# A graph network with edge stages 2 and 3 reordered: messages prepared tile by tile, fourteen row groups squared first

## The chip, the cores and the metric

The kernel runs on one core of a Trainium2 chip. The metric is the device time of one execution in microseconds (us). The engines are TensorE (PE in the profile, with its weight loads as PEld), VectorE (DVE), ScalarE (ACT), GpSimd (POOL) and SyncE (SP). SP issues nearly all plain transfers from one queue that runs in program order; POOL issues the indirect transfers, the gathers and scatters of single rows.

## What is computed

Three rounds of a graph network on 50000 nodes of 128 features with 12500 edges sorted by destination, and then one linear aggregation. Everything is fp32. The core of the reference:

```python
for l in range(3):
    msg = relu(h[src] + edge_attr)
    agg = segment_sum(msg, dst, num_segments=n)
    z = (1.0 + eps[l]) * h + agg
    u = z @ W1[l] + b1[l]
    u = gamma[l] * (u - u.mean(0)) * rsqrt(u.var(0) + 1e-5) + beta[l]
    h = relu(relu(u) @ W2[l] + b2[l])
    h_list.append(h)
x2 = layernorm(x + concat(h_list) @ lin_w + lin_b)
h = x2 @ W.T
out = layernorm(x2 + segment_sum(h[src], dst, n) + h)
```

## The kernel before

Nodes are handled in 98 groups of 512 rows (a tile of 128 partitions by 4 rows by 128 features, 256 KB), edges in 98 tiles of 128. A layer l (0 to 2 in the code, stages 1 to 3 in the text) has an edge stage and a dense stage. The mean and variance for the batch norm come from sums, so the edge stage must see all groups and all edges before the dense stage can start.

**Edge stage, TensorE.** For each tile t, `sum_tile` multiplies the messages by an equality matrix and so sums edges with the same destination (L946); `cross_tile` three tiles later multiplies totals by mixed rows (L951); and for each group g, `gram_sums` multiplies the group's rows by themselves and adds to one bank (L901, "squaring a group", 4 matmuls that the profile counts as 8). Before, one loop over steps s does `gram_sums(s)` and, six steps behind (LEAD), `sum_tile(s - 6)`. So six groups are squared ahead of the first sum, and each tile then has one group beside it.

**Messages.** The edge tiles lie in 17 chunks of 2, 5, then twelve times 7, then 4, 2, 1 tiles (SIZES, STARTS). Three pairs of buffers (`got` for gathered source rows, `ea` for edge features) hold a chunk each. For a chunk, POOL gathers source rows tile by tile (`gather_src`, L454), SP loads the edge features (`load_ea`, L293), DVE adds the two over the whole chunk (`add_edge_attr`, L642), and ACT applies relu over the whole chunk (`relu_msg`, L1106), both issued two tiles ahead of the chunk's first sum. `inject` (L655, DVE) then carries the running total from tile to tile: it waits for `tile_sum` of tile t and for `msg_up`, and the next sum waits for it. ACT copies totals (`copy_total`, L1116), DVE makes the new rows and the mix (`add_total` L666 or L664 in stage 1, `make_mix` L671).

**SP's order in edge stages 2 and 3.** SP first waits until all rows of the layer are stored, then loads five groups of h rows (`load_h`, L274, six `xg` buffers; each load waits for the squaring six groups back), the weights, three chunks of edge features, and then one group per step. At a chunk's first tile t it issues `load_ea` for two chunks on, which waits for `tile_sum` to reach t, that is for the sum of tile t - 1. SP runs five steps ahead of TensorE's squaring and so eleven tiles ahead of its sums in this order.

**End of an edge stage.** POOL finishes the gathers, then scatters the updated rows into z (`put_rows`, L492) chunk by chunk of 7 tiles. `gather_src` of chunk c waits for the add of chunk c - 3 (`msg_add`). The first loads of z for the dense stage (L322) wait for as many scattered chunks as touch their rows; since destinations crowd at low numbers, that is three chunks for the first pair of groups. In stage 1 the scatters also wait until all scaled rows of z are stored. Meanwhile PE, DVE and ACT compute the batch norm.

**Stage 1** has more work in each step: x is transposed (L917), multiplied by the first part of lin_w (L926), scaled and stored (L627, L633), with two gathers per tile on POOL.

**Dense stages** are TensorE-bound loops over 98 groups (L970, L978, L984, L992, and L1003 in the last).

Of the kernel before, what the change touches and what calls it, by code (L numbers as in the profile page):

```python
# [7 lines left out]
ALU = mybir.AluOpType  # L8
# [21 lines left out]
XS = 6  # L30
OS = 4
ZS = 4
TS = 6
LEAD = 6
OPEN = 6
TILE_LAG = 8
RING_X2 = 6
# [26 lines left out]
def tiles_through(n):  # L64

    return n // NSC * TILES + STARTS[n % NSC] + SIZES[n % NSC]


def final_steps():
# [10 lines left out]
def gnn_kernel(nc, x, src, dst, edge_attr, eps, W1, b1, gamma, beta, W2, b2, lin_w, lin_b, Wc, out):  # L80
# [16 lines left out]
    with ExitStack() as ctx:  # L97
# [140 lines left out]
        def _(sp):  # L238
# [125 lines left out]
                    sp.dma_start(out_groups[g], o_out[k][:, :, :]).then_inc(o_stored[k], 16)  # L364

            for l in range(LAYERS):
                if l:
                    for k in range(2):
                        sp.wait_ge(row_stored[k], 16 * PAIRS * l)
                        sp.wait_ge(z_stored[k], 16 * PAIRS * l)  # L370
                for g in range(XS - 1):
                    load_h(l, g)
                load_weights(l)
                for c in range(RING):
                    load_ea(l, c)
                for s in range(TILES + LEAD):
                    if XS - 1 <= s + XS - 1 < GROUPS:
                        load_h(l, s + XS - 1)
                    if l == 0 and s < GROUPS:
                        store_z0(s)  # L380
                    if l == 0 and 2 <= s < GROUPS + 2:
                        store_y0(s - 2)
                    t = s - LEAD
                    if 0 < t < TILES and t == STARTS[CHUNK_OF[t]] and CHUNK_OF[t] + RING - 1 < NSC:
                        load_ea(l, CHUNK_OF[t] + RING - 1)
                if l == 0:
                    for k in range(OS):
                        sp.wait_ge(z0_stored[k], 16 * len(range(k, GROUPS, OS)))
                        sp.wait_ge(y0_stored[k], 16 * len(range(k, GROUPS, OS)))
                if l == LAYERS - 1:  # L390
                    sp.wait_ge(tile_sum, TILES * LAYERS)
                    sp.wait_ge(gram_mm, GROUPS * LAYERS)
                    for k in range(2):
                        sp.wait_ge(hT_stored[k], 16 * PAIRS * (LAYERS - 1))
                    load_lin(0)
                for g in range(ZS):
                    load_z(l, g)
                for i in range(GROUPS + 4):
                    if l == LAYERS - 1 and i + 1 < GROUPS:
                        load_lin(i + 1)  # L400
                    if i >= 1 and i - 1 + ZS < GROUPS:
                        load_z(l, i - 1 + ZS)
                    if l < LAYERS - 1:
                        if 0 <= i - 2 < GROUPS:
                            store_hT(l, i - 2)
                        if 0 <= i - 3 < GROUPS:
                            store_h(l, i - 3)
                            store_z(l + 1, i - 3)
                    else:
                        if 0 <= i - 4 < GROUPS:  # L410
                            store_x2(i - 4)
                        if i >= GROUPS:
                            load_x2(i - GROUPS)
# [12 lines left out]
        def _(pool):  # L426
# [19 lines left out]
            def gather_src(l, c):  # L446
                n = l * NSC + c
                k = n % RING
                if n >= RING:
                    pool.wait_ge(msg_add, n - RING + 1)  # L450
                rows = H_flat[l]
                for u in range(SIZES[c]):
                    t = STARTS[c] + u
                    pool.indirect_dma_start(got[k][:, u, :], None, rows, bass.IndirectOffsetOnAxis(src_i[:, t:t + 1], 0),  # L454
                                            bounds_check=rows.shape[0] - 1, oob_is_err=False).then_inc(src_in[k], 16)
# [85 lines left out]
        def _(dve):  # L541
# [91 lines left out]
                dve.tensor_tensor(y0_out[k][:, :, :], psY[:, :].rearrange("p (r d) -> p r d", d=D),  # L633
                                  linb_bc[:, :, :].to_broadcast([P, R, D]), ALU.add).then_inc(row_up, 1)

            def add_edge_attr(l, c):
                n = l * NSC + c
                k = n % RING
                rows = slice(0, SIZES[c])
                dve.wait_ge(src_in[k], 16 * slot_tiles(n))  # L640
                dve.wait_ge(ea_in[k], 16 * slot_chunks(n))
                dve.tensor_tensor(ea[k][:, rows, :], ea[k][:, rows, :], got[k][:, rows, :], ALU.add).then_inc(msg_add, 1)  # L642

            def inject(l, t):

                c = CHUNK_OF[t]
                u = t - STARTS[c]
                dve.wait_ge(tile_sum, l * TILES + t)
                if l < LAYERS:
                    dve.wait_ge(msg_up, l * NSC + c + 1)  # L650
                    total, rows = psS[(t - 1) % 3], ea[(l * NSC + c) % RING]
                else:
                    dve.wait_ge(x2_src[c % RING_X2], 16 * x2_tiles(c))
                    total, rows = psW[(t - 1) % 2], got_x2[c % RING_X2]
                dve.scalar_tensor_tensor(rows[0:1, u, :], total[0:1, 0:D], cont[:, t:t + 1], rows[0:1, u, :],  # L655
                                         ALU.mult, ALU.add).then_inc(inj_up, 1)
# [111 lines left out]
            for l in range(LAYERS):  # L768
                for s in range(TILES + LEAD + 3):
                    t = s - LEAD  # L770
                    if 0 <= t < TILES - 1:
                        inject(l, t + 1)
                    if l == 0 and 2 <= s < GROUPS + 2:
                        add_y0(s - 2)
                    if 0 <= t - 1 < TILES:
                        add_total(l, t - 1)
                    if 0 <= t - 2 < TILES:
                        make_mix(l, t - 2)
                    if l == 0 and s < GROUPS:
                        scale_x(s)  # L780
                    if -2 <= t < TILES - 2 and t + 2 == STARTS[CHUNK_OF[t + 2]]:
                        add_edge_attr(l, CHUNK_OF[t + 2])
                    if l == 0 and s < FOURS:
                        compare(s)
                    if l == 0 and s == TILES // 2:
                        order_tables()
                    if l == 0 and s == TILES // 4:
                        centre_weights()
                    if s == TILES + 3:
                        sum_h(l)  # L790
                assert batch_norm(l) == BN_STEPS
                if l < LAYERS - 1:
                    for g in range(GROUPS):
                        copy_h(l, g)
                else:
                    for i in range(GROUPS + 1):
                        if i >= 1:
                            y_rstd(i - 1)
                        if i < GROUPS:
                            y_add(i)  # L800
                        if i >= 1:
                            y_shift(i - 1)
                        if i < GROUPS:
# [79 lines left out]
        def _(pe):  # L883
# [45 lines left out]
            def sum_tile(l, t):  # L929
# [4 lines left out]
                if t:  # L934
                    pe.wait_ge(inj_up, l * (TILES - 1) + t)
                elif l < LAYERS:
                    pe.wait_ge(msg_up, n + 1)
                else:
                    pe.wait_ge(x2_src[0], 16 * x2_tiles(0))
                if l < LAYERS:  # L940
# [64 lines left out]
                last.then_inc(l_mm, 1)  # L1005

            for l in range(LAYERS):
                for s in range(TILES + LEAD + 3):
                    t = s - LEAD
                    if 0 <= t < TILES:  # L1010
                        sum_tile(l, t)
                    if l == 0 and s < FOURS:
                        spread_ids(s)
                    if l == 0 and s < GROUPS:
                        transpose_x(s)
                    if s < GROUPS:
                        gram_sums(l, s)
                    if l == 0 and 1 <= s < GROUPS + 1:
                        linear_x(s - 1)
                    if 0 <= t - 3 < TILES:  # L1020
                        cross_tile(l, t - 3)
                batch_norm(l)
                n = l * GROUPS
                transpose_z(n)
# [64 lines left out]
        def _(act):  # L1089
# [12 lines left out]
            def relu_msg(l, c):  # L1102
                n = l * NSC + c
                k = n % RING
                act.wait_ge(msg_add, n + 1)
                act.activation(ea[k][:, 0:SIZES[c], :], ea[k][:, 0:SIZES[c], :], ACT.Relu).then_inc(msg_up, 1)  # L1106

            def copy_total(l, t):

# [53 lines left out]
            for l in range(LAYERS):  # L1163
                for s in range(TILES + LEAD):
# [2 lines left out]
                        copy_xT(s)  # L1167
                    if t >= 0:
                        copy_total(l, t)
                    if -2 <= t < TILES - 2 and t + 2 == STARTS[CHUNK_OF[t + 2]]:  # L1170
                        relu_msg(l, CHUNK_OF[t + 2])
# [101 lines left out]
```

## Time and profile before

| | us |
|---|---|
| median of 3 runs (2560.18 to 2568.65) | 2565.02 |
| the profiled execution | 2561.86 |
| its span | 2560.00 |
| edge stage 1 with its end, 0 to 353 | 353 |
| dense stage 1, 353 to 783.5 | 430.5 |
| edge stage 2 with its end, 783.5 to 965 | 181.5 |
| dense stage 2, 965 to 1398 | 433 |
| edge stage 3 with its end, 1398 to 1579 | 181 |
| dense stage 3, 1579 to 2246 | 667 |
| final stage, 2246 to 2560 | 314 |

The page gives TensorE 90% of the span, VectorE 46%, ScalarE 50%, GpSimd 48%. The lines of a timeline read: start, duration, engine, line, what is written and read, and in brackets the idle time in front with what ended it. A duration in the timeline covers the whole pipelined instruction, so the distance between two starts is what an instruction costs in a row. Line numbers are those of the kernel before.

### The profile page before, as it was taken

Reading aid. Unit: us, or ns where it says so; the run is one execution under the profiler, and the core shown is the slowest. Engines: PE = TensorE matmul, PEld = TensorE weight load, DVE = VectorE, ACT = ScalarE, POOL = GpSimd, SP = SyncE. Lnnn points to the kernel's source line nnn. Section 1 sums busy time; section 2 is a strip of 40 time slices with the busy share of each in tenths; the row PEclk is TensorE's granted clock in tenths of the full one; section 3 lists DMA queues with packets and bytes.
Section 4 is the critical chain, followed back from the end, with each engine's and each line's share of the span. In section 5 each row is a group of like instructions: output and inputs, shape, how many; then the busy total and the mean of one; then the engine's idle time right before and its main releaser. Section 6 shows DMA issues by size and latency. Waiting matters only on the chain.

```text
span 2560.0 us, 46154 instructions
## 1 busy us (share of the span) xinstructions
PE 2312.9 (90%) x13171; PEld 1676.7 (65%) x13171; DVE 1186.3 (46%) x4439; ACT 1273.1 (50%) x2880; POOL 1225.8 (48%) x1194
## 2 busy tenths in 40 slices
PE   6989969999997979999998897999999999977774
PEld 6989935555556974555554895766666666667763
DVE  5766623333333552333332553444444444468875
ACT  2333336666662325666665332444444444468884
POOL 6877577711115877752111777761111101067672
PEclk9999979999998988999999997999999999999998
DMA  7999838877778856887776884676666666666585
GB/s 239 321 305 346 305 130 288 296 259 254 260 249 259 264 162 231 289 282 257 254 258 234 275 265 133 230 240 200 213 205 202 209 196 211 193 201 195 176 269 163
DMA packets 363938, 609.35 MB, mean 238 GB/s; under 512 B 54443, under 2 KB 94606, under 8 KB 363690
## 3 DMA queue, kind: packets, MB, share of 16 engines
q1 hardware_dynamic: 326058, 534.29, 63.3%
q0 software_dynamic: 37632, 72.11, 9.4%
q8 instruction: 111, 1.82, 0.3%
q14 instruction: 137, 1.12, 0.1%
HBM read 328.73 MB, written 282.50 MB: 239 GB/s over the span
## 4 chain that ended last, share of the span: by engine, by line
PE 64%; POOL 10%; issue 7%; DVE 7%; DMA 5%; ACT 4%; SPq 2%; POOLq 0%; DVEq 0%; ACTq 0%
PE ps L984 19%; PE ps L978 18%; PE ps L1003 8%; PE ps L970 5%; PE ps L901 5%; POOL got L454 4%; POOL hd L484 4%; PE ps L992 3%; DMA z<-z_rows 3%; PE ps L946 2%; POOL z_rows L492 1%; PE ps L1057 1%; PE ps L1068 1%; DVE ystat L814 1%; ACT ystd L1161 1%
## 5 line engine op out<-in xcount | busy, mean ns | idle before, releaser
L484 POOL DMA_INDIRECT hd<-z_rows,dst_i x294 | 294.0, 1000 | 977.3 <-DMA z_rows<-z_new 895.2
L978 PE MATMUL ps<-zT,w 128*128 128x512 f32 x1176 | 562.0, 601 | 4.3 <-ACT zT L1122 4.3
L984 PE MATMUL ps<-vT,w 128*128 128x512 f32 x1176 | 553.3, 593 | 0.0
L1133 ACT ACTIVATE vT<-ps,bn_bias,bn_scale 128x512 f32<-128x512 f32 x588 | 457.2, 778 | 55.5 <-PE ps L978 16.8
L724 DVE COPY row<-ps 128x512 f32<-128x512 f32 x196 | 135.5, 692 | 626.4 <-PE ps L992 617.5
L978 PEld LDWEIGHTS ps<-zT,w 128*128 128x128 f32 x1176 | 225.4, 192 | 287.7 <-issue 280.9
L492 POOL DMA_INDIRECT z_rows<-hd,put_i x294 | 287.6, 978 | 112.3 <-issue 81.7
L901 PE MATMUL ps<-xg 128*128 128x128 f32 (+1 forms) x2352 | 317.7, 280 | 22.4 <-DMA xg<-h_rows 22.4
L901 PEld LDWEIGHTS ps<-xg 128*128 128x128 f32 (+1 forms) x2352 | 293.5, 197 | 23.3 <-DMA xg<-h_rows 23.3
L984 PEld LDWEIGHTS ps<-vT,w 128*128 128x128 f32 x1176 | 200.7, 191 | 140.5 <-issue 140.5
L970 PEld LDWEIGHTS ps<-ident,z 128*128 128x128 f32 x1176 | 146.7, 143 | 215.9 <-issue 125.2
L1151 ACT ACTIVATE hT<-ps,b_c 128x512 f32<-128x512 f32 x194 | 133.3, 687 | 258.9 <-PE ps L984 258.9
L454 POOL DMA_INDIRECT got<-h_rows,src_i x196 | 224.4, 1145 | 59.7 <-issue 58.8
L1149 ACT ACTIVATE hT<-ps,b_c 128x512 f32<-128x512 f32 x98 | 67.3, 687 | 355.3 <-PE ps L984 355.3
L970 PE MATMUL ps<-ident,z 128*128 128x128 f32 x1176 | 181.0, 277 | 51.2 <-DMA z<-z_rows 50.8
L655 DVE SCALAR_TENSOR_TENSOR ea<-ps,cont,ea 1x128 f32<-1x128 f32 x336 | 113.6, 338 | 214.4 <-PE ps L946 169.3
L1116 ACT ACTIVATE tot<-ps,rep_c 128x128 f32<-128x128 f32 x294 | 107.5, 366 | 180.5 <-DVE ea L655 165.2
L1122 ACT COPY zT<-ps 128x512 f32<-128x512 f32 x294 | 169.6, 577 | 49.4 <-PE ps L970 49.0
L731 DVE RECIPROCAL ystd<-ystd 128x4 f32<-128x4 f32 x98 | 17.4, 178 | 351.7 <-ACT ystd L1161 351.7
L946 PE MATMUL ps<-ea,eq 128*128 128x128 f32 x678 | 136.8, 284 | 26.9 <-DVE ea L655 25.3
L1003 PE MATMUL ps<-lin,got 128*128 128x128 f32 x784 | 151.8, 275 | 1.6 <-ACT hT L1149 1.6
L1003 PE MATMUL ps<-lin,ea 128*128 128x128 f32 x784 | 151.6, 275 | 0.0
(160 smaller groups left out, 3809.8 us busy)
## 6 DMA issues: line engine op xcount, KB each, us to landing
z<-z_rows SPq DMA_DIRECT2D x392, 256.0 KB
z_rows<-z_new SPq DMA_DIRECT2D x344, 256.0 KB
h_cols<-hT SPq DMA_DIRECT2D x196, 256.0 KB, 2.7
h_rows<-row SPq DMA_DIRECT2D x196, 256.0 KB, 2.9
xg<-h_rows SPq DMA_DIRECT2D x196, 256.0 KB, 3.4
got<-h_cols SPq DMA_DIRECT2D x98, 256.0 KB, 2.7
ea<-h_cols SPq DMA_DIRECT2D x98, 256.0 KB, 3.2
xg<-y_rows SPq DMA_DIRECT2D x98, 256.0 KB, 4.1
```

Of the source, the lines that this page charges most:

```text
L454: pool.indirect_dma_start(got[k][:, u, :], None, rows, bass.IndirectOffsetOnAxis(src_i[:, t:t + 1], 0), bounds_check=rows.shape[0] - 1, oo ...
L484: pool.indirect_dma_start(hd[:, t, :], None, rows, bass.IndirectOffsetOnAxis(dst_i[:, t:t + 1], 0), bounds_check=rows.shape[0] - 1, oob_is ...
L492: pool.indirect_dma_start(Z_flat, bass.IndirectOffsetOnAxis(put_i[:, t:t + 1], 0), hd[:, t, :], None, bounds_check=NODES - 1, oob_is_err=F ...
L724: dve.tensor_copy(row[k][:, :, :], psR[:, :].rearrange("p (r d) -> p r d", d=D)).then_inc(row_up, 1)
L901: last = pe.matmul(psG[:, 0:D], rows, rows, start=first, stop=final)
L946: pe.matmul(total[:, 0:D], eq[:, t, :], rows[:, t - STARTS[c], :], start=True, stop=True).then_inc(tile_sum, 1)
L970: last = pe.transpose(psZ[:, r * P:(r + 1) * P], z[q][:, r * D:(r + 1) * D], ident[:, :])
L978: pe.matmul((psU0, psU1)[c][:, :], w1[:, c * D:(c + 1) * D], zT[n % 2][:, :], start=True, stop=True).then_inc(u_up, 1)
L984: last = pe.matmul(psH[:, :], w2[:, c, :], vT[n % 2][:, c, :], start=c == 0, stop=c == 1)
L1003: last = pe.matmul(psL[g % 2][:, r * D:(r + 1) * D], cols[:, r * P:(r + 1) * P], lin[:, y, :], start=y == 1, stop=y == LAYERS)
L1122: act.copy(zT[n % 2][:, :], psZ[:, :]).then_inc(zT_up, 1)
L1133: act.activation(vT[n % 2][:, c, :], (psU0, psU1)[c][:, :], ACT.Relu, bias=bn_bias[:, c:c + 1], scale=bn_scale[:, c:c + 1]).then_inc(v_up, 1)
```

## The change

`add_edge_attr` and `relu_msg` now take one tile of 128 edges instead of a chunk, in all three layers. A function `added(t)` says how many tiles have been issued once DVE and ACT have come to tile t: t + 3, from t = 8 on t + 4, and from t = 12 on t + 5. At the first tile of a chunk DVE still waits for all gathers of that chunk. `msg_add` and `msg_up` now count tiles, and `gather_src` of chunk c waits for the adds of all tiles of chunk c - 3.

In edge stages 2 and 3, TensorE squares EARLY = 14 groups before the first sum, and spreads the other 84 over the 98 tiles with `squared(t)`: six groups to seven tiles, and none at a chunk's first tile. SP no longer waits for all rows to be stored. It loads the first six groups and three chunks of edge features in the dense stage before, from its middle on, and then follows TensorE's new order: at tile t the groups that TensorE squares at tile t, and then, at a chunk's first tile, the edge features of two chunks on.

```diff
+EARLY = 14
+def squared(t):
+    return EARLY + max(t, 0) * (GROUPS - EARLY) // TILES
+def added(t):
+    return min(max(t + 3 + (t >= 8) + (t >= 12), 0), TILES)
...
+                    for g in range(XS, EARLY):
+                        load_h(l, g)
+                        if g == XS + 4:
+                            load_weights(l)
+                    for t in range(TILES):
+                        for g in range(squared(t), squared(t + 1)):
+                            load_h(l, g)
+                        if t and t == STARTS[CHUNK_OF[t]] and CHUNK_OF[t] + RING - 1 < NSC:
+                            load_ea(l, CHUNK_OF[t] + RING - 1)
...
+                        j = i - GROUPS // 2
+                        if 0 <= j < XS:
+                            load_h(l + 1, j)
+                        elif XS <= j < XS + RING:
+                            load_ea(l + 1, j - XS)
...
-                    pool.wait_ge(msg_add, n - RING + 1)
+                    pool.wait_ge(msg_add, tiles_through(n - RING))
...
-                rows = slice(0, SIZES[c])
-                dve.wait_ge(src_in[k], 16 * slot_tiles(n))
-                dve.wait_ge(ea_in[k], 16 * slot_chunks(n))
-                dve.tensor_tensor(ea[k][:, rows, :], ea[k][:, rows, :], got[k][:, rows, :], ALU.add).then_inc(msg_add, 1)
+                if u == 0:
+                    dve.wait_ge(src_in[k], 16 * slot_tiles(n))
+                    dve.wait_ge(ea_in[k], 16 * slot_chunks(n))
+                dve.tensor_tensor(ea[k][:, u, :], ea[k][:, u, :], got[k][:, u, :], ALU.add).then_inc(msg_add, 1)
...
-                    if -2 <= t < TILES - 2 and t + 2 == STARTS[CHUNK_OF[t + 2]]:
-                        add_edge_attr(l, CHUNK_OF[t + 2])
+                    for ahead in range(added(t - 1), added(t)):
+                        add_edge_attr(l, ahead)
...
+                    for g in range(EARLY):
+                        gram_sums(l, g)
+                    for t in range(TILES + 3):
+                        if t < TILES:
+                            sum_tile(l, t)
+                            for g in range(squared(t), squared(t + 1)):
+                                gram_sums(l, g)
+                        if t >= 3:
+                            cross_tile(l, t - 3)
...
-                act.activation(ea[k][:, 0:SIZES[c], :], ea[k][:, 0:SIZES[c], :], ACT.Relu).then_inc(msg_up, 1)
+                row = ea[(l * NSC + c) % RING][:, t - STARTS[c], :]
+                act.wait_ge(msg_add, l * TILES + t + 1)
+                act.activation(row, row, ACT.Relu).then_inc(msg_up, 1)
```

SP's queue at the start of edge stage 2 before (xg are loads of h rows, ea loads of edge features; w, bn_in and b_c the weights, which stand between the first and the second row):

```order
L274 DMA xg<-h_rows 128x512 x5
...
L293 DMA ea<-in_edge_attr 128x2x128
L293 DMA ea<-in_edge_attr 128x5x128
L293 DMA ea<-in_edge_attr 128x7x128
L274 DMA xg<-h_rows 128x512 x9
L293 DMA ea<-in_edge_attr 128x7x128
L274 DMA xg<-h_rows 128x512 x5
```

And SP's queue at the same place of the changed kernel, with the first six groups and three chunks issued long before:

```order
L285 DMA xg<-h_rows 128x512 x5
...
L285 DMA xg<-h_rows 128x512 x5
L304 DMA ea<-in_edge_attr 128x7x128
L285 DMA xg<-h_rows 128x512 x4
L304 DMA ea<-in_edge_attr 128x7x128
L285 DMA xg<-h_rows 128x512 x6
```

Before, 14 groups stood ahead of the first edge-feature load that waits for a sum (for tile 2 to begin), of which TensorE squares seven before that sum; now 16 groups (six of them loaded earlier) stand ahead of it, and TensorE squares all but the last two before that sum. Groups that TensorE needs next stand behind it.

TensorE's order around a chunk's first tile (the fourth row is a sum, and the sixth the next one), in the changed kernel; before, every sum was followed by four matmuls of a group:

```order
L926 MATMUL ps<-xg 128x128 x4
L976 MATMUL ps<-mix,tot 128x129
L971 MATMUL ps<-ea,eq 128x128
L976 MATMUL ps<-mix,tot 128x129
L971 MATMUL ps<-ea,eq 128x128
L926 MATMUL ps<-xg 128x128 x4
```

Moved away from between the two sums is one group of squaring; the group behind the second sum is the first that SP loads after the edge-feature load.

## Rows read from the trace of the kernel before

**Rows 1.** Busy time 834 to 937 us: length, PE, PEld, DVE, ACT, POOL; clock; DMA share.
```profile
834.00:937.00 103.00, 95.26 (x831) 93.54 (x832) 61.34 (x220) 34.33 (x80) 81.74 (x70) 1.00 0.85 253
```
**Rows 2.** Timeline of TensorE from a chunk's first sum on, edge stage 2.
```profile
834.53 0.49 PE L946 MATMUL ps<-ea,eq 128*128 128x128 f32 x2 [0.80 <-DVE ea L655]
834.86 1.06 PE L901 MATMUL ps<-xg 128*128 128x128 f32 x8
835.75 0.39 PE L951 MATMUL ps<-mix,tot 128*128 128x129 f32 x2
...
837.09 0.39 PE L951 MATMUL ps<-mix,tot 128*128 128x129 f32 x2
```
**Rows 3.** Timeline of the other engines there.
```profile
831.89 2.04 POOL L454 DMA_INDIRECT got<-h_rows,src_i  x1 [0.30 <-issue]
831.98 1.07 DVE L642 TENSOR_TENSOR ea<-ea,got 128x896 f32<-128x896 f32 x1
833.09 0.95 ACT L1106 ACTIVATE ea<-ea 128x896 f32<-128x896 f32 x1 [0.99 <-DVE ea L642]
```
**Rows 4.** SP's queue, and landing times of h loads: steady, late behind ea, stage start.
```profile
823.47 0.43 SPq L293 DMA_DIRECT2D ea<-in_edge_attr  x1
...
833.91 0.43 SPq L293 DMA_DIRECT2D ea<-in_edge_attr  x1
...
DMA to landing us min/median/max: 2.9/3.4/4.5
...
xg<-h_rows SPq DMA_DIRECT2D x1, 256.0 KB, 3.8
...
DMA to landing us min/median/max: 5.6/5.6/5.6
```
**Rows 5.** TensorE's sums late in the stage, with no squaring between them.
```profile
940.53 0.49 PE L946 MATMUL ps<-ea,eq 128*128 128x128 f32 x2 [0.21 <-DVE ea L655]
...
941.46 0.49 PE L946 MATMUL ps<-ea,eq 128*128 128x128 f32 x2
```
**Rows 6.** Two pauses of TensorE, each with the busy time and clock behind it.
```profile
800.32 1.16 PE L901 MATMUL ps<-xg 128*128 128x128 f32 x8 [3.43 <-DMA xg<-h_rows]
...
1420.28 0.49 PE L946 MATMUL ps<-ea,eq 128*128 128x128 f32 x2 [2.24 <-DVE ea L655]
...
801.80:805.20 3.40, 3.40 (x18) 3.30 (x16) 1.11 (x2) 1.10 (x2) 2.67 (x3) 0.51 0.89 280
...
1420.30:1425.00 4.70, 4.70 (x42) 4.70 (x43) 2.74 (x12) 1.47 (x4) 3.79 (x4) 1.00 0.90 276
```
**Rows 7.** Timeline of edge stage 2: first gather, first scatter, last sums, batch norm, z.
```profile
790.22 1.00 POOL L454 DMA_INDIRECT got<-h_rows,src_i  x1 [0.30 <-issue]
...
932.34 1.06 POOL L492 DMA_INDIRECT z_rows<-hd,put_i  x1 [0.30 <-DVE hd L666]
...
936.69 0.39 PE L946 MATMUL ps<-ea,eq 128*128 128x128 f32 x2
...
954.48 0.16 DVE L713 TENSOR_TENSOR bn_bias<-bn_mu,bn_in 128x2 f32<-128x2 f32 x1
...
961.99 3.21 SPq L322 DMA_DIRECT2D z<-z_rows  x4
```
**Rows 8.** Chain that ended last: tile 13's gather until it landed, edge stage 2.
```profile
807.14 3.86 DMA got<-h_rows,src_i
...
813.64 0.49 PE ps L946 x2
```
**Rows 9.** Edge stage 1: message adds, one pause of TensorE, POOL's longest wait.
```profile
142.99 1.09 DVE L642 TENSOR_TENSOR ea<-ea,got 128x896 f32<-128x896 f32 x1 [0.20 <-DMA got<-in_x,src_i]
...
271.24 1.07 DVE L642 TENSOR_TENSOR ea<-ea,got 128x896 f32<-128x896 f32 x1
...
291.30 1.07 DVE L642 TENSOR_TENSOR ea<-ea,got 128x896 f32<-128x896 f32 x1
...
294.54 1.13 PE L926 MATMUL ps<-lin,zT 128*128 128x128 f32 x8 [0.97 <-DVE hT L633]
...
POOL z_rows L492 <- DVE hd L664: 21.4, 1, 21.4
```

More of the change, by code:

```diff
@@ L366, in _ @@
             for l in range(LAYERS):
[L367 to L385, printed above, removed]
+                if l == 0:
+                    for g in range(XS - 1):
+                        load_h(l, g)
+                    load_weights(l)
+                    for c in range(RING):
+                        load_ea(l, c)
+                    for s in range(TILES + LEAD):
+                        if XS - 1 <= s + XS - 1 < GROUPS:
+                            load_h(l, s + XS - 1)
+                        if s < GROUPS:
+                            store_z0(s)
+                        if 2 <= s < GROUPS + 2:
+                            store_y0(s - 2)
+                        t = s - LEAD
+                        if 0 < t < TILES and t == STARTS[CHUNK_OF[t]] and CHUNK_OF[t] + RING - 1 < NSC:
+                            load_ea(l, CHUNK_OF[t] + RING - 1)
+                else:
+                    for g in range(XS, EARLY):
+                        load_h(l, g)
+                        if g == XS + 4:
+                            load_weights(l)
+                    for t in range(TILES):
+                        for g in range(squared(t), squared(t + 1)):
+                            load_h(l, g)
+                        if t and t == STARTS[CHUNK_OF[t]] and CHUNK_OF[t] + RING - 1 < NSC:
+                            load_ea(l, CHUNK_OF[t] + RING - 1)
                 if l == 0:
@@ L634, in add_y0, with add_edge_attr @@
                                   linb_bc[:, :, :].to_broadcast([P, R, D]), ALU.add).then_inc(row_up, 1)
-            def add_edge_attr(l, c):
+            def add_edge_attr(l, t):
+                c = CHUNK_OF[t]
+                u = t - STARTS[c]
                 n = l * NSC + c
                 k = n % RING
-                rows = slice(0, SIZES[c])
-                dve.wait_ge(src_in[k], 16 * slot_tiles(n))
-                dve.wait_ge(ea_in[k], 16 * slot_chunks(n))
-                dve.tensor_tensor(ea[k][:, rows, :], ea[k][:, rows, :], got[k][:, rows, :], ALU.add).then_inc(msg_add, 1)
+                if u == 0:
+                    dve.wait_ge(src_in[k], 16 * slot_tiles(n))
+                    dve.wait_ge(ea_in[k], 16 * slot_chunks(n))
+                dve.tensor_tensor(ea[k][:, u, :], ea[k][:, u, :], got[k][:, u, :], ALU.add).then_inc(msg_add, 1)
             def inject(l, t):
@@ L649, in inject @@
                 if l < LAYERS:
-                    dve.wait_ge(msg_up, l * NSC + c + 1)
+                    dve.wait_ge(msg_up, l * TILES + t + 1)
                     total, rows = psS[(t - 1) % 3], ea[(l * NSC + c) % RING]
@@ L936, in sum_tile @@
                 elif l < LAYERS:
-                    pe.wait_ge(msg_up, n + 1)
+                    pe.wait_ge(msg_up, l * TILES + 1)
                 else:
@@ L1007, in _ @@
             for l in range(LAYERS):
[L1008 to L1021, printed above, removed]
+                if l == 0:
+                    for s in range(TILES + LEAD + 3):
+                        t = s - LEAD
+                        if 0 <= t < TILES:
+                            sum_tile(l, t)
+                        if s < FOURS:
+                            spread_ids(s)
+                        if s < GROUPS:
+                            transpose_x(s)
+                            gram_sums(l, s)
+                        if 1 <= s < GROUPS + 1:
+                            linear_x(s - 1)
+                        if 0 <= t - 3 < TILES:
+                            cross_tile(l, t - 3)
+                else:
+                    for g in range(EARLY):
+                        gram_sums(l, g)
+                    for t in range(TILES + 3):
+                        if t < TILES:
+                            sum_tile(l, t)
+                            for g in range(squared(t), squared(t + 1)):
+                                gram_sums(l, g)
+                        if t >= 3:
+                            cross_tile(l, t - 3)
                 batch_norm(l)
@@ L1100, in copy_xT, with relu_msg @@
                     act.activation(to[:, :, 0:TAIL_P], of[:, :, 0:TAIL_P], ACT.Copy, accum_out=h_sums[:, g:g + 1]).then_inc(xT_up, 1)
[L1102 to L1105, printed above, removed]
-                act.activation(ea[k][:, 0:SIZES[c], :], ea[k][:, 0:SIZES[c], :], ACT.Relu).then_inc(msg_up, 1)
+            def relu_msg(l, t):
+                c = CHUNK_OF[t]
+                row = ea[(l * NSC + c) % RING][:, t - STARTS[c], :]
+                act.wait_ge(msg_add, l * TILES + t + 1)
+                act.activation(row, row, ACT.Relu).then_inc(msg_up, 1)
             def copy_total(l, t):
@@ L1169, in _ @@
                         copy_total(l, t)
-                    if -2 <= t < TILES - 2 and t + 2 == STARTS[CHUNK_OF[t + 2]]:
-                        relu_msg(l, CHUNK_OF[t + 2])
+                    for ahead in range(added(t - 1), added(t)):
+                        relu_msg(l, ahead)
                 act.wait_ge(bn_var_up, l + 1)
```

## The prediction

> **What bounds the kernel now.** I read the table of stretches first, then the timelines of TensorE, of the other engines and of SP's queue inside edge stage 2, and last the chain. Edge stage 2 with its end takes 181.5 us; stage 3 is its twin. In its middle, 834 to 937 us, TensorE is busy 95.3 of 103 us at full clock [rows 1]. There a tile takes 1.34 us, from one cross product (835.75) to the next (837.09): squaring a group is 0.89 of it (834.86 to 835.75), the sum and the cross product 0.22 or 0.23 each [rows 2]. SP's loads of edge features, one per chunk of seven tiles, lie 10.44 us apart (823.47, 833.91) [rows 4], where 7 x 1.34 is 9.38: once in seven tiles TensorE loses 1.07, in front of a chunk's first sum, which shows 0.80 of idle time [rows 2]. The cause is in [rows 3]: DVE's add over a chunk takes 1.07, ACT's relu 0.95, one after the other, and the carry from tile to tile stands behind both. A chunk so takes 10.45 us, and there are twelve such chunks per stage.
>
> Two things run beside TensorE. POOL issues 98 gathers without a pause. One takes 1.00 + 0.30 of issue, but from 790.22 to the first scatter at 932.34 it is 1.45 on average [rows 7], since one that meets the big add takes 2.04 [rows 3]. And the end of the stage is not TensorE's. The first scatter starts at 932.34, right behind the last gather, and the first load of z follows 29.65 us later, at 961.99 [rows 7]. So what counts in these stages is when POOL's last gather is issued.
>
> **What the change takes away.** Per chunk the 1.07 us: per-tile adds and relus lie three to five tiles ahead. A tile of the add should cost DVE a few tenths, and DVE is busy 61 of 103 us [rows 1], so seven of these beside the 0.6 us of idle time in each tile are hidden. One group in seven tiles is also gone, 0.89 us less for TensorE. But a tile without squaring is not 0.45 us: two sums without squaring between them start 0.93 apart [rows 5], the carry's round trip. So TensorE's own chunk would be 6 x 1.34 + 0.93 = 8.97.
>
> **What it adds: SP's queue stops at the edge features.** Before, SP was eleven tiles ahead of the sums; its load of edge features at 823.47 [rows 4] found its sum long done and went out at the pace of the squaring. In the changed order the load of edge features at a chunk's first tile 7k waits for the sum of tile 7k - 1, and the next h load, which TensorE needs right behind the sum of tile 7k + 1, is queued behind it. I call the end of the sum of tile 7k - 1 time 0.
> - SP: the edge-feature load starts at about 0.05 and takes 0.43 to issue; the h load starts at 0.5.
> - The h load lands after 3.4 (median), 4.5 at most in the steady stretch; one issued 2 us behind an edge-feature load took 3.8; one issued behind three loads of edge features at the start of the stage took 5.6 [rows 4]. Here it follows one such load of 448 KB by half a microsecond. The nearest row is the 3.8 one, and with a little more behind a fuller queue I take 4.0. Bounds 3.4 and 5.6. So it lands at 4.5 (3.9 to 6.1).
> - TensorE needs it at 0.89 (squaring) + 0.22 (cross) + 0.93 (the next sum after this one) + 0.22 = about 2.2. It stops for 4.5 - 2.2 = 2.3 us.
> - From the landing: 0.89 + 0.22 + 0.22 to the end of the sum of tile 7k + 2, then four tiles of 1.34 to the end of the sum of tile 7k + 6, together 6.7.
>
> The chunk takes 4.5 + 6.7 = 11.2 us (10.6 to 12.8) in place of 10.45. A new wait, more than twice the one removed.
>
> The Trainium skill, page "DMA: Bandwidth & Descriptors", section "Queues, rings and completion order", says that on each DMA engine descriptors are consumed in ring order. By that the h rows wait for the whole of the edge features in front of them, which agrees with the 5.6 us in [rows 4] and speaks for a landing above 3.4; if instead both shared the engines evenly, the landing would be near 3.4 and the chunk near 10.6.
>
> **What the pause does to the clock.** The trace has six pauses of TensorE of 2.2 to 3.5 us outside the long ones between stages, and [rows 6] has two. After the one that ended at 800.32 the granted clock is 0.51, that is 1.2 GHz in place of 2.4, for some 3.4 us; after the one that ended at 1420.28 it stays 1.00. The same count over all six is three to three. A half-clock stretch of 3.4 us in which TensorE is busy throughout costs 1.7 us. The new pause recurs in every chunk, with 0.5 us of idle time (the 0.93 between the sums) just in front of it. I take half of the pauses, 0.85 us per chunk, with bounds 0 and 1.7. A chunk then takes 12.05, which is 1.6 more than before.
>
> **How many chunks are on the path.** POOL's rate is unchanged until tile 13: its gather landed at 811.0 before [rows 8]. The first sum comes some 4 us earlier, since rows and edge features are there and fourteen groups are squared while the gathers start. But the chunks of tiles 2, 7 and 14 wait for all their gathers, POOL starts when it did, and DVE waits for them one step earlier or more: tile 7 at 812 in place of 813.6 [rows 8], tile 14's add at its last gather, near 821.5. I put the end of tile 13's sum at 822.3, before it was 822.0. What the early squaring saved is used up there. From there to tile 90 are eleven chunks: 11 x 1.6 = 17.6 us. The gather of the last tile waits, by the ring of three buffers, for the add of tile 90, issued at step 86. Before, POOL had started the first scatter at 932.34, 4.6 us before the end of tile 90's sum at 936.9 [rows 7]; now POOL runs ahead and stops, and starts it some 3 us before: + 1.3. With + 0.3 at entry a stage costs 17.6 + 1.3 + 0.3 = 19.2 us more. The batch norm ended at 954.6, 7 us before the load of z [rows 7], and stays in that cover. Stages 2 and 3: + 38.4.
>
> **Edge stage 1.** Here only the messages change. Chunk adds lie 20.06 us apart (271.24 to 291.30), against 7 steps of 2.70 = 18.9, and TensorE's pause of 0.97 follows each [rows 9]. Twelve of these would be 13.8 us. POOL is the limit in the first half: at 142.99 the add waited for its gather [rows 9], and the changed kernel asks for a chunk's gathers two steps (5.4 us) earlier, against some 5 us that POOL gains by not meeting the big add five times. So until then nothing is won, and of the twelve I count seven: 8 us. As faster steps also ask more of the DMA engines, which I can't bound better, I keep 0 to 13. The gain reaches the end, as POOL's scatters wait there 21.4 us for the last rows of z [rows 9]. - 8.
>
> **Dense stages.** Nine transfers, 2.4 MB, move into each of dense stages 1 and 2. TensorE bounds these and loads of z run three groups ahead: 0, at most 2 us.
>
> **Sum.** 2561.9 (the profiled execution, span 2560.0) + 38.4 - 8 = 2592.3. The median is 3.2 above that execution: 2595.5. I say 2594.
>
> **Rivals.**
> 1. The same pause, but the clock holds. For it: the stretch at 1420.30 [rows 6]. A stage costs 11 x 0.75 + 1.6 = 9.9; total 2565 + 19.8 - 8 = 2577.
> 2. Each pause drops the clock, or h rows land at 5 us and more: 11 x 2.35 + 1.6 = 27.5 per stage; 2565 + 55 - 5 = 2615 and upwards.
> 3. Faster: the h loads are not late. It decides at a landing below 2.2 us after the sum, for which SP would have to be past the edge-feature load by then; against it stands the queue's order. POOL would then bound: 98 gathers at 1.30 are 127.4 us, before it was 142.1; per-tile adds still meet some of them, so half of the difference, 8 us per stage, is won. 2565 - 16 - 8 = 2541.
> 4. The change shifts nothing: landings near 3.4, the clock holds, and stage 1 gains what the others lose: 2565 + 2 x (11 x 0.2 + 1.6) - 8 = 2565.
>
> A rule weighed for rival 3: the page "GPSIMD Engine Reference" of the Trainium skill, section "1. Specifications", says that GpSimd shares its SBUF interfaces with VectorE and contends with DVE instructions that have two SBUF inputs. The 2.04 us gather beside the add agrees; by it the seven small adds per chunk would still hold POOL up now and then, and the gain of rival 3 would be at its lower end.
>
> **Chances.** Forecast 0.45, rival 1 0.2, rival 2 0.15, rival 3 0.1, rival 4 0.1. This kernel can be told from no change at about 0.3%, 7.7 us, so up to 2557 is faster and from 2573 slower. Faster 0.11; within 0.3% 0.14; slower 0.75. The range leaves out rival 3, and of rival 2 the part beyond 2618: 2564 to 2618.
>
> **What would show it.** In edge stage 2 after: TensorE stops in every chunk behind the second sum for about 2.3 us, ended by a DMA of xg, and no longer waits 0.80 us for the carry at a chunk's first sum. Sums of tile 7k lie 11 to 13 us apart. Some stretches show a granted clock near 0.5. SP's waits name the sum, not only the squaring. The last gather is issued near 950. The stretch from 0 to the first load of z in stage 1 is some 8 us shorter. I am wrong if TensorE has no DMA waits there, if the chunks lie under 10.4 us apart, or if the stage's end follows something other than POOL.

## The result and the profile after

| | us |
|---|---|
| median before (4 runs, 2560.18 to 2568.65) | 2566.4 |
| median after (4 runs, 2608.57 to 2616.45) | 2610.6 |
| ratio, with its 95% interval | 1.018 (1.0155 to 1.0205) |
| forecast and its range | 2594 (2564 to 2618) |
| span of the profiled execution, before and after | 2560.0 and 2606.7 |

The changed kernel is slower by 1.8%, on the side that was forecast, inside the range and 17 us above the forecast: + 29 us was forecast, + 44 measured. Where the 46.7 us between the two profiled spans lie is read from the first load of z of each dense stage in SP's queue. The changed kernel:

```profile
343.04 2.90 SPq L333 DMA_DIRECT2D z<-z_rows  x4
...
984.17 3.20 SPq L333 DMA_DIRECT2D z<-z_rows  x4
1627.21 3.09 SPq L333 DMA_DIRECT2D z<-z_rows  x4
```

Before, these stood at 350.25, 961.99 and 1576.04. Stage 1 is 7.2 us shorter. From the first to the second it is now 641.1 us where it was 611.7 (+ 29.4), from the second to the third 643.0 where it was 614.1 (+ 29.0), and from the third to the end 979.5 where it was 984.0 (- 4.5).

The timeline of TensorE at a chunk's first tile in edge stage 2 answers to [rows 2] (the second L971 is the sum of the chunk's second tile, L926 the squaring):

```profile
843.93 1.06 PE L926 MATMUL ps<-xg 128*128 128x128 f32 x8
844.82 0.39 PE L976 MATMUL ps<-mix,tot 128*128 128x129 f32 x2
845.04 0.39 PE L971 MATMUL ps<-ea,eq 128*128 128x128 f32 x2
845.27 0.39 PE L976 MATMUL ps<-mix,tot 128*128 128x129 f32 x2
845.86 0.49 PE L971 MATMUL ps<-ea,eq 128*128 128x128 f32 x2 [0.21 <-DVE ea L680]
848.98 1.16 PE L926 MATMUL ps<-xg 128*128 128x128 f32 x8 [2.63 <-DMA xg<-h_rows]
```

The wait of 0.80 us for the carry in front of a chunk's first sum is gone, and behind the second sum stands a wait of 2.63 us for rows. SP's queue shows why; it answers to [rows 4]:

```profile
817.56 0.38 SPq L304 DMA_DIRECT2D ea<-in_edge_attr  x1
818.03 2.88 SPq L285 DMA_DIRECT2D xg<-h_rows  x6
...
844.12 0.38 SPq L304 DMA_DIRECT2D ea<-in_edge_attr  x1
844.60 3.09 SPq L285 DMA_DIRECT2D xg<-h_rows  x6
855.97 0.38 SPq L304 DMA_DIRECT2D ea<-in_edge_attr  x1
```

SP sleeps until the sum at 843.70 is done, issues the edge features at 844.12, and only then, at 844.60, six loads of h rows in a burst. The first lands at 848.93, 4.3 us later. From the row at 817.56 to that of ten chunks on, at 947.07, a chunk takes 12.95 us; it was 10.45. The next chunk, to 957.28, takes 10.2, so that the eleven together take 12.70 each.

The last three edge-feature loads of a stage are smaller, of 256, 128 and 64 KB in place of 448. The h load behind them, issued at 934.90, 947.55 and 957.75, lands after 3.3, 2.7 and 2.8 us, and the pause is shorter. POOL pauses near the end of the stage too, so the rest of the DMA traffic is not the same in these rows:

```profile
938.22 1.16 PE L926 MATMUL ps<-xg 128*128 128x128 f32 x8 [1.56 <-DMA xg<-h_rows]
950.28 1.16 PE L926 MATMUL ps<-xg 128*128 128x128 f32 x8 [0.98 <-DMA xg<-h_rows]
960.62 1.16 PE L926 MATMUL ps<-xg 128*128 128x128 f32 x8 [1.11 <-DMA xg<-h_rows]
```


The wait table of 820 to 950 us, and the clock in a stretch behind one pause and in one behind another (columns as in [rows 1]):

```profile
POOL got L477 <- DVE ea L667: 32.7, 9, 5.7
...
PE ps L926 <- DMA xg<-h_rows: 23.6, 10, 2.7
```
```profile
837.40:840.80 3.40, 3.40 (x20) 3.40 (x19) 1.73 (x8) 1.06 (x4) 2.53 (x3) 0.58 0.56 209
850.50:853.90 3.40, 3.40 (x33) 3.40 (x33) 2.48 (x11) 1.53 (x5) 1.45 (x1) 1.00 0.51 196
```

Ten pauses, 23.6 us. The one that ended at 835.49 is followed by a stretch mostly at 1.2 GHz, the one that ended at 848.98 is not. In the kernel before, POOL's gathers of this stage ran back to back, 96 of 98 with nothing in front but their issue and two with 0.3 us behind an add:

```profile
POOL got L454 <- issue: 29.3, 96, 0.3
POOL got L454 <- DVE ea L642: 0.6, 2, 0.3
```

Now POOL waits for the adds 32.7 us in the stretch of 820 to 950 us, and at the end of the stage it looks so:

```profile
941.98 0.99 POOL L477 DMA_INDIRECT got<-h_rows,src_i  x1 [5.73 <-DVE ea L667]
943.28 1.60 POOL L477 DMA_INDIRECT got<-h_rows,src_i  x1 [0.30 <-issue]
953.63 1.45 POOL L477 DMA_INDIRECT got<-h_rows,src_i  x1 [8.76 <-DVE ea L667]
955.38 1.06 POOL L515 DMA_INDIRECT z_rows<-hd,put_i  x1 [0.30 <-issue]
```

The last gather waits 8.76 us for the add of tile 90, and the first scatter starts at 955.38 where it started at 932.34.

### The profile page after: what moved, and what is told of

Same layout as the page of the kernel before. It is cut to its first block, busy times and chain, and to the rows that moved or that the text cites. A ratio compares the mean times of both kernels' runs of the same rounds, so it can differ in the third digit from the quotient of the medians.

```text
span 2606.7 us, 46636 instructions
## 1 busy us (share of the span) xinstructions
PE 2332.6 (89%) x13171; PEld 1696.4 (65%) x13171; DVE 1201.5 (46%) x4682; ACT 1319.8 (51%) x3123; POOL 1195.5 (46%) x1194
## 4 chain that ended last, share of the span: by engine, by line
PE 70%; DMA 9%; issue 6%; POOL 6%; DVE 4%; ACT 3%; SPq 1%; POOLq 0%; ACTq 0%; DVEq 0%
PE ps L1009 18%; PE ps L1003 18%; PE ps L1028 8%; PE ps L926 7%; PE ps L995 5%; DMA xg<-h_rows 4%; PE ps L1017 3%; DMA z<-z_rows 3%; POOL got L477 2%; PE ps L971 2%; POOL hd L507 2%; PE ps L951 2%; PE ps L976 2%; PE ps L1103 1%; POOL z_rows L515 1%
## 5 line engine op out<-in xcount | busy, mean ns | idle before, releaser
L926 PE MATMUL ps<-xg 128*128 128x128 f32 (+1 forms) x2352 | 336.2, 291 | 62.1 <-DMA xg<-h_rows 62.0
L926 PEld LDWEIGHTS ps<-xg 128*128 128x128 f32 (+1 forms) x2352 | 309.6, 206 | 69.0 <-DMA xg<-h_rows 69.0
L477 POOL DMA_INDIRECT got<-h_rows,src_i x196 | 207.7, 1060 | 137.0 <-DVE ea L667 84.3
L1141 ACT ACTIVATE ea<-ea 128x128 f32<-128x128 f32 x294 | 90.1, 309 | 139.5 <-DVE ea L667 139.2
L971 PE MATMUL ps<-ea,eq 128*128 128x128 f32 x678 | 141.7, 292 | 15.2 <-DVE ea L680 13.9
```

What stands on the lines that cost most here:

```text
L926: last = pe.matmul(psG[:, 0:D], rows, rows, start=first, stop=final)
L971: pe.matmul(total[:, 0:D], eq[:, t, :], rows[:, t - STARTS[c], :], start=True, stop=True).then_inc(tile_sum, 1)
```

## The experiments

Each is compared with the kernel before on the same chip, in interleaved rounds. The theory: a load of h rows is queued behind a load of edge features that waits for the newest sum; the pause this makes, and the clock that falls behind it, are the loss. The rivals: the small adds and relus per tile cost the time; or the clock costs nothing.

| run | median us | ratio to before (95%) | stage 1 | to 2nd z load | to 3rd |
|---|---|---|---|---|---|
| before | 2564 to 2567 | 1 | 350.3 | 611.7 | 614.1 |
| changed | 2610.6 | 1.018 (1.0155 to 1.0205) | 343.0 | 641.1 | 643.0 |
| h loads five tiles ahead | 2546.1 | 0.9915 (0.9891 to 0.994) | 345.9 | 608.3 | 610.3 |
| messages only | 2545.7 | 0.9912 (0.9888 to 0.9937) | 346.3 | 608.1 | 607.4 |
| order only | 2603.1 | 1.0135 (1.0103 to 1.0167) | 351.3 | 634.3 | 632.8 |
| 20 products in the pause | 2631.8 | 1.0246 (1.0219 to 1.0272) | 343.7 | 652.2 | 650.8 |
| 10 products in the pause | 2588.9 | 1.0092 (1.0075 to 1.0109) | 343.2 | 634.2 | 629.2 |
| half the gathers | 2494.9 | 0.9725 (0.9709 to 0.9741) | 331.4 | 592.1 | 592.7 |
| h loads two tiles ahead | 2546.7 | 0.9936 (0.9911 to 0.996) | 345.0 | 608.4 | 609.2 |
| rows first | 2588.9 | 1.0091 (1.0071 to 1.011) | 345.2 | 633.6 | 624.0 |

The last three columns are from the profiled executions: the first load of z, and the distances to the next two.

### h loads five tiles ahead

```diff
+LOAD_LEAD = 5
+def loaded(t):
+    return squared(min(t + LOAD_LEAD, TILES)) if t else EARLY
...
-                        for g in range(squared(t), squared(t + 1)):
+                        for g in range(loaded(t), loaded(t + 1)):
                             load_h(l, g)
                         if t and t == STARTS[CHUNK_OF[t]] and CHUNK_OF[t] + RING - 1 < NSC:
                             load_ea(l, CHUNK_OF[t] + RING - 1)
```

> The changed kernel, but SP issues the loads of h rows five tiles ahead of the edge-feature load (same transfers, same waits, other order in SP's queue). Theory of the pause (h loads stand behind a load that waits for the last sum, 2.3 to 2.9 us of idle TensorE per chunk, and the clock drop behind it): both go, a chunk falls from 13.1 us to at most 10, bounded by POOL's gathers; 2535 to 2555 us. Rival (the small adds and relus per tile, or their meeting with POOL, cost the time): no more than 5 us change, 2605 to 2615 us.

Measured 2546.1 us, 64 less than the changed kernel, by an order of SP's queue alone. No wait of TensorE for h rows is left in the table of 820 to 930 us. What waits there now is DVE's add, for gathers:

```profile
DVE ea L673 <- DMA got<-h_rows,src_i: 17.3, 9, 4.2
```

So the theory of the pause holds against that of the small adds, which are all still there.

### Messages only

```diff
+                    for ahead in range(added(t - 1), added(t)):
+                        add_edge_attr(l, ahead)
...
-                pool.wait_ge(msg_add, n - RING + 1)
+                pool.wait_ge(msg_add, tiles_through(n - RING))
```

with `add_edge_attr` and `relu_msg` per tile as in the changed kernel; TensorE's and SP's order as before.

> The kernel before with the adds and relus per tile alone; order of TensorE and SP as before. Theory of the pause: no DMA pause of TensorE; stage 1 is 7 us shorter as in the changed kernel, stages 2 and 3 lose the 1.07 us per chunk up to what POOL's gathers allow, 0 to 10 us each; 2538 to 2560 us. Rival (the per-tile messages are the loss): 2585 to 2610 us.

Measured 2545.7 us. The half of the change that deals with messages is a gain of 0.9% by itself. It equals the run above within its interval, so no gain of the other half (fourteen groups early, six of them loaded in the dense stage, 84 spread over 98 tiles) can be seen even without the pause: 608.3 and 610.3 us with it, 608.1 and 607.4 without. The 98 gathers and what lies between them take 139.0 and 137.5 us up to the first scatter in the two stages, where they took 142.1 and 142.0. POOL is busy with them for 104.2 us in stage 2, in place of 112.3, and its last gather now waits 5.25 us for the add of tile 90.

### Order only

The changed kernel with adds and relus over whole chunks again, two tiles ahead.

```diff
-                    for ahead in range(added(t - 1), added(t)):
-                        add_edge_attr(l, ahead)
+                    if -2 <= t < TILES - 2 and t + 2 == STARTS[CHUNK_OF[t + 2]]:
+                        add_edge_attr(l, CHUNK_OF[t + 2])
```

> The changed kernel with adds and relus over whole chunks again, two tiles ahead, so that only the order of TensorE and SP and the early loads are changed. Theory of the pause: the pause and the clock drop stay, the 7 us in stage 1 go back, and 0 to 1.1 us per chunk are added in stages 2 and 3: 2615 to 2645 us. Rival (per-tile messages are the loss): near the kernel before, 2560 to 2575 us.

Measured 2603.1 us, below the 2615 to 2645 that I had expected, and 7 below the changed kernel although stage 1 gives its 7 to 8 us back. The side is right, as the pause stays, but I had added the stall of the chunk to the pause. TensorE's timeline:

```profile
842.07 0.39 PE L974 MATMUL ps<-mix,tot 128*128 128x129 f32 x2
843.25 0.49 PE L969 MATMUL ps<-ea,eq 128*128 128x128 f32 x2 [0.80 <-DVE ea L678]
843.65 0.49 PE L974 MATMUL ps<-mix,tot 128*128 128x129 f32 x2
844.17 0.49 PE L969 MATMUL ps<-ea,eq 128*128 128x128 f32 x2
845.87 1.66 PE L924 MATMUL ps<-xg 128*128 128x128 f32 x8 [1.21 <-DMA xg<-h_rows]
```

The old wait of 0.80 us is back, and the wait for rows is 1.21 in place of 2.63. The rows are under way from the sum before both. Whatever TensorE does or waits for in that time is hidden, the old stall too; removing that stall in the changed kernel only made the pause longer. That would leave the two kernels equal in stages 2 and 3, and this one is 7 and 10 us shorter there. The trace shows fewer half-clock stretches: in stage 2 five of the ten chunks have one, against eight of ten in the changed kernel, and most chunks without one take 11.4 us against 11.85. Why there are fewer is not shown.

### The pause filled

```diff
+FILL = 20
...
                             sum_tile(l, t)
+                            if t >= 8 and t - STARTS[CHUNK_OF[t]] == 1:
+                                for _ in range(FILL):
+                                    pe.matmul(psX[:, 0:P], ident[:, :], ident[:, :], start=True, stop=True)
```

> The changed kernel with 20 extra products of the identity with itself (about 2.2 us at full clock, into a bank that is free there) on TensorE in each pause, behind the second sum of every chunk from tile 7 on; nothing reads their result. Theory that the clock drop costs 1.7 us for each of nine to ten pauses per stage: the granted clock stays 1.00 there and the time falls by 25 to 35 us, to 2575 to 2587 us, although TensorE does more. Rival (the clock drops cost nothing, since the next pause takes them up): 2608 us or more.

Measured 2631.8 us. I had mis-sized the filling: the profile counts each fp32 product as two matmuls, and 20 products took 4.46 us (836.45 to 840.91), well past the landing of the rows. The time so says nothing about the clock, but two things can be read. TensorE's granted clock is 1.00 in these chunks, and a chunk takes 13.43 us (SP's rows at 834.38 and 847.81), which is 4.46 and 8.97, just what the prediction had for TensorE alone.

With FILL = 10:

> As the run with 20 extra products, but with 10 (that run showed 4.46 us for 20, twice what was meant, and a chunk of 13.4 us at full clock). 2.2 us now fill the pause of about 2.5 us without outlasting it. Theory that the half clock behind a pause costs TensorE up to 1.7 us: the clock stays 1.00 and a chunk takes 6.7 + 4.6 = 11.3 to 11.5 us in place of 13; 2570 to 2582 us. Rival (the drops cost nothing beside the pause): 2605 us or more.

Measured 2588.9 us. The stretch and the pause:

```profile
837.00:937.00 100.00, 95.16 (x814) 91.91 (x813) 55.38 (x236) 39.78 (x118) 61.10 (x58) 1.00 0.61 209
```
```profile
845.50 2.40 PE L1056 MATMUL ps<-ident 128*128 128x128 f32 x20
848.35 1.16 PE L927 MATMUL ps<-xg 128*128 128x128 f32 x8 [0.46 <-DMA xg<-h_rows]
```

TensorE does more work and the kernel is 22 us faster, as the clock stays at 2.4 GHz through the stretch. The clock's part of the loss is so about 11 us per stage on average (6.9 in stage 2 and 13.8 in stage 3 of the profiled executions). The time is 7 us above the expected range, because a chunk at full clock is not 11.3 us but 11.86 (SP's rows at 831.80 and, nine chunks on, 938.55), which the changed kernel's chunk of 844.12 to 855.97 = 11.85, with no half-clock stretch in it, shows as well.

### Half the gathers

The kernel with h loads five tiles ahead, in which every second gather of a chunk is left out in all layers; such a tile adds the gathered rows of the tile in front, so its sums are of other rows.

```diff
-                for u in range(SIZES[c]):
+                for u in range(0, SIZES[c], 2):
...
-    dve.tensor_tensor(ea[k][:, u, :], ea[k][:, u, :], got[k][:, u, :], ALU.add)
+    dve.tensor_tensor(ea[k][:, u, :], ea[k][:, u, :], got[k][:, u - u % 2, :], ALU.add)
```

> The kernel with h loads five tiles ahead (2546 us), with every second gather of a chunk left out in all three layers: a tile without one adds the gathered rows of the tile in front. Theory that POOL's gathers bound edge stages 2 and 3 once the pause is gone: the last gather leaves when the add of tile 90 is done, at TensorE's pace of 9.0 us per chunk, and each stage loses 15 to 25 us more; 2490 to 2515 us. Rival (TensorE and the carry bound them): 2535 us or more.

Measured 2494.9 us. A chunk takes 8.96 us, TensorE's own time:

```profile
815.89 0.38 SPq L310 DMA_DIRECT2D ea<-in_edge_attr  x1
824.85 0.38 SPq L310 DMA_DIRECT2D ea<-in_edge_attr  x1
833.81 0.76 SPq L310 DMA_DIRECT2D ea<-in_edge_attr  x1
```

So with the pause gone POOL's gathers bound these stages: 17 us of each hang on them. They also bounded part of stage 1, which is 14.5 us shorter here than with all gathers. Fewer gathers are also less DMA traffic; this run does not part that from POOL's own time.

### h loads two tiles ahead

LOAD_LEAD = 2 in the first experiment's edit (by that edit the changed kernel would have LOAD_LEAD = 0).

> As the kernel with h loads five tiles ahead of the edge-feature load, but two tiles ahead (in the changed kernel it is one). One more squared group stands between the sum waited for and the late load, 1.34 us: the pause falls from 2.5 to about 1.1 us, a chunk takes about 10 us, and the clock drops in few chunks or none; 2546 to 2562 us. Rival (any wait of SP for the sum costs the same): 2600 us or more.

Measured 2546.7 us, the same as five tiles ahead. The expectation had miscounted its own edit: SP is two tiles further on than in the changed kernel, and the rows of two more squared groups (those of tiles 7k + 1 and 7k + 2) are loaded before the edge-feature load, not of one. TensorE so needs the late load 2.7 us later, about the length of the whole pause, and that is enough; whether one group would be is not shown. In the wait table of 820 to 940 us the waits for h rows are down to this:

```profile
PEld ps L932 <- DMA xg<-h_rows: 1.3, 4, 0.5
...
PE ps L932 <- DMA xg<-h_rows: 0.3, 1, 0.3
```

### Rows first

```diff
                         if t and t == STARTS[CHUNK_OF[t]] and CHUNK_OF[t] + RING - 1 < NSC:
+                            sp.wait_ge(tile_sum, l * TILES + t)
+                            load_h(l, sent)
+                            sent += 1
                             load_ea(l, CHUNK_OF[t] + RING - 1)
```

> The changed kernel, where at a chunk's first tile SP still waits for the same sum but then issues one load of h rows first and the edge features behind it. This parts the wait from the transfer in front. Theory (both count: 0.5 us of issue and some 0.7 us of data in front): the load is issued 0.5 us sooner and lands after 3.4 in place of 4.2 us, the pause falls to about 1.3 us, a chunk to 10.3 us, with few clock drops; 2552 to 2572 us. Rival (only the wait counts, not what is in front): pause 2.0 us, drops stay, 2590 us or more.

Measured 2588.9 us, worse than I had expected and just under the rival's 2590. Both had looked at one load only. TensorE's timeline:

```profile
847.33 0.49 PE L976 MATMUL ps<-ea,eq 128*128 128x128 f32 x2 [0.20 <-DVE ea L685]
848.39 1.16 PE L931 MATMUL ps<-xg 128*128 128x128 f32 x8 [0.57 <-DMA xg<-h_rows]
852.31 2.08 PE L931 MATMUL ps<-xg 128*128 128x128 f32 x8 [2.32 <-DMA xg<-h_rows]
```

The first load is early now and costs 0.57 us. The second stands behind the edge features in its place, and its pause is 2.32. A transfer in front thus counts, beside the wait: the first load is issued at 845.59 and its rows are used at 848.39, 2.8 us later; the second, issued at 846.48 behind the edge features, is used 5.8 us later. The pause moves to whichever load is first behind them. This chunk has one of the 1.2 GHz stretches too. In stage 3 the clock holds (0.99 from 1430 to 1575 us), and that stage is 9.6 us shorter than stage 2.

The Trainium skill, "DMA: Bandwidth & Descriptors", section "Queues, rings and completion order", says that each DMA engine consumes descriptors in ring order. The traces agree: h rows behind 448 KB of edge features land 4.3 us after their issue in the changed kernel, behind 128 KB after 2.7, and the wait for them goes to the second load when the first stands in front.

## Why the prediction came out as it did

**What bounds the kernel before.** Held: what counts is when POOL's last gather is issued. POOL's gathers left no gap before, so TensorE's 1.07 us per chunk were not on the path at all. Messages per tile shorten the stages by only 3.6 and 6.7 us, about what the gathers gain (3.1 and 4.5); half the gathers, with the h loads ahead, give some 17 more.

**SP's queue stops at the edge features.** Held in each part: the place of the pause, its cause, and its length (predicted 2.3 us; measured 23.6 us in ten pauses). Two or five tiles more of lead remove it.

**The length of a chunk.** This step was mis-sized. I had 12.05 us and it is 12.95 over the ten chunks from tile 14 on. Three of its terms are short:
- the landing, "the nearest row is the 3.8 one ... I take 4.0"; 4.3 was measured;
- the rest from the landing, "together 6.7", counts from start to start. The last sum is only there when it has passed through: from 848.98 to the end of the sum of 855.55 + 0.39 it is 6.96. These two make the chunk at full clock 11.85 in place of 11.2;
- the clock, "I take half of the pauses". In stage 2 eight of the ten chunks counted have a 1.2 GHz stretch behind their pause, and so have eight of ten in stage 3. At 12.95 - 11.85 = 1.1 us per chunk they cost more than the 0.85 I had put, though each costs about 1.5 and not 1.7 (seven of the eight in stage 2 take 13.1 to 13.6 us), perhaps since part of TensorE's work in a chunk is waiting for the carry anyway. That last reason is only argued.

The eleventh chunk goes the other way. I gave all eleven the same pause, and the smaller edge-feature loads at the end make it shorter: eleven chunks take 139.7 us where they took 114.9, + 24.8 in place of + 17.6.

**How many chunks are on the path.** Eleven behind tile 13, as predicted, but the pause begins a chunk earlier. The first sum comes 3.6 us earlier, counted from the stage before's first load of z (some 4 predicted). Then TensorE already waits 2.92 us for rows in the chunk of tile 7, with the half clock behind it, which stood nowhere in the sum: the end of tile 13's sum is 2.6 us later on that count, where I had 0.3.

**The end of the stage.** Held: the last gather waits for the add of tile 90, and the scatters and the first load of z follow by nearly the same distance as before (955.38 to 984.17 is 28.8 us; it was 29.65). The size did not: the first scatter starts 1.9 us before the end of tile 90's sum, not some 3, against 4.7 before. That is + 2.9 in place of + 1.3.

Together 2.6 + 24.8 + 2.9 - 0.9 = 29.4 us for stage 2 (the last term is the shorter way to the load of z), which is what it shows, where the prediction had 0.3 + 17.6 + 1.3 = 19.2. Each of its three terms was too small.

**Edge stage 1.** The size held: 8 us predicted, 7.2 in the changed kernel's trace. It scatters, 4 to 7.2 in the executions with messages per tile. That seven of twelve chunks gain was my guess, and no run tests it.

**Dense stages.** Held at 0 for the moved transfers: the first gather of stages 2 and 3 comes 440.3 and 441.5 us after the first load of z of the dense stage, and came after 440.0 and 442.7. The last part is 4.5 us shorter, which was in no term. When dense stage 3 starts, its clock is 0.86 over the first 20 us, against 0.72 before:

```profile
1629.90:1650.00 20.10, 18.58 (x73) 10.85 (x74) 1.94 (x9) 9.53 (x15) 15.22 (x17) 0.86 0.59 196
```

That would be some 0.14 of 20 us, 2.8 of the 4.5. But the last part varies from 979.5 to 986.2 us over the ten profiled executions, in all of which its code is the same, so the 4.5 may be no effect of the change.

**The rivals.** That the clock holds would have been 2577; the trace shows it doesn't. That each pause drops it was nearly so, and its 2615 is nearer to the 2610.6 than the forecast is. The faster case, 2541, lies near the 2546.1 of the run with the h loads ahead, but not by its parts: stages 2 and 3 won 3.4 and 3.8 us there where it had 8 each, and stage 1 won 4.4 where it had 8. POOL's last gather there waits 2.2 and 1.2 us for the add of tile 90, so POOL alone did not bound the end.

## What to carry to other kernels

When the consumer's order changes, follow the in-order DMA queue item by item: a transfer that used to be issued long after its condition was met can become the one that waits for the newest result, and what the consumer needs next stands behind it. Before removing a stall, ask what lies beside it; with the old stall back, the new pause is 1.21 us in place of 2.63. And price a change on the path that ends the stage: TensorE lost 1.07 us per chunk, but the end hung on POOL's gathers, and removing the stall won 3.6 and 6.7 us of a stage, not the 12.8 of twelve chunks.

## What the runs showed that I had not expected

- The length of a pause does not tell whether the half clock follows. It did behind three of six pauses of 2.2 to 3.5 us before; in eight of ten chunks in each of stages 2 and 3 of the changed kernel, with pauses of 1.4 to 2.7 us; in five of ten chunks of "order only" in stage 2, with waits for rows of 0.8 to 1.2 us beside the old stall; and the clock held through stage 3 of "rows first", with two pauses per chunk, the longer up to 2.4 us. What decides it is not shown.
- Useless work can pay. Ten extra products per chunk, 2.2 us in each pause, made the changed kernel 22 us faster (2610.6 to 2588.9), and the granted clock in that stretch was 1.00.
- A POOL gather beside DVE's add and mix over one tile (0.27 us each) takes 1.45 us (the one at 953.63), one beside the add over seven tiles 2.04, against 1.00 alone. By the Trainium skill ("GPSIMD Engine Reference", section "1. Specifications") GpSimd's SBUF interfaces are shared with VectorE and contended for by DVE instructions with two SBUF inputs; the two durations agree with that. The smaller adds cost POOL little: 98 gathers took 139.5 us from the first to the first scatter with h loads ahead (785.81 to 925.32), 142.1 before.
